# Attention with the values held in the array and the turned probabilities streamed, inverse row sums spread by matmul

## The chip, the cores and the metric

One core of a Trainium2 chip runs the whole program. The metric is device time in microseconds (us) of one execution. PE is TensorE's matmul, PEld its weight load, DVE is VectorE, ACT ScalarE, POOL GpSimd, SP SyncE.

## The reference, cut to what matters

The program is two layers on 16 sequences of 256 tokens with 128 features. Layer 0 is a recurrence gated by a mixture of 8 experts, layer 1 an attention gated by a mixture of 160 experts of which each token takes 8. Only the attention of layer 1 is changed. For each sequence, with 16 heads of 64:

```python
q, k, v = proj(wq, bq), proj(wk, bk), proj(wv, bv)      # (16 sequences, 16 heads, 256 tokens, 64)
scores = jnp.einsum('bhqd,bhkd->bhqk', q, k) * scale
attn = jax.nn.softmax(scores, axis=-1)
ctx = jnp.einsum('bhqk,bhkd->bhqd', attn, v)
ctx = ctx.transpose(0, 2, 1, 3).reshape(b, s, HEADS * HEAD_DIM)
return jnp.einsum('bsd,hd->bsh', ctx, wo) + bo
```

## The kernel before, in words

Every engine has its own program, written out by hand; engines wait for each other by counting semaphores, and each works off its instructions in order. The attention is cut in two halves of 8 sequences (`attend_half(0, 0)` and `attend_half(HB, 1)` on each engine). Between the halves run the 160 experts. During half 0 GpSimd scatters tokens into the experts' slots (L469) and VectorE finds the experts' weights (`weights_of`, L1377); during half 1 GpSimd gathers the experts' rows (L479) and VectorE adds them up (`add_row`, L1387 and L1390), four rows to a pair. SyncE starts loading the experts' slots only when all scatters have landed and the last output of half 0 is out (L399 to L403).

The unit of work in a half is a pair of heads, p; a sequence b has 8 pairs, j = 0 to 7. Head h = 2p + a, a = 0 or 1. Tokens lie in two chunks of 128, called i for queries and kc for keys. TensorE's program for a pair (`attend`, L963) interleaves three pairs:

1. `both_scores` (L911) of pair p, each score in three reduced-precision passes, the two heads on different halves of the array's rows; it waits for `qk_ready`.
2. `turn_probs` (L922) of the second head of pair p − 1: four transposes.
3. `values` (L933) of the first head of pair p − 1.
4. `turn_ctx` (L946) of pair p − 2: two transposes of the normalised context.
5. `qk_mm` (L887): q and k of pair p + 1.
6. `turn_probs` of the first head of pair p.
7. `values` of the second head of pair p − 1.
8. `v_mm_` (L900) of pair p + 1 and `project` (L953) of pair p − 2.

In `values` the turned probabilities (128 keys x 128 queries) are held in the array and the 64 columns of v stream, so that the context comes out with queries on the partitions:

```python
for i in range(2):
    for kc in range(2):
        last = nc.tensor.matmul(ps_ctx[:, P * i + HD * a:P * i + HD * a + HD],
                                probsT[:, a, kc, P * i:P * i + P],
                                v_sb[:, j % 2, kc, HD * a:HD * a + HD], start=(kc == 0), stop=(kc == 1))
```

VectorE's program for a pair (`attend`, L1442): both maxima (L1447), four `weights_of` or `add_row`, `probs_out` of the first head (L1416, copy L1421), `qk_low` of pair p + 1 (L1403, which raises `qk_ready`), `values_out` of pair p + 1 (L1412), once a sequence `output_out` (L1438), then `normalise` of pair p − 1: a reciprocal of the row sums (L1426) and a product (L1430) into `ctx_sb`. ScalarE (`attend`, L614): for each head two exponentials (L623) that also sum their rows; behind those of the first head `probs_out` of the previous head (L604), `ctx_out` (L612), the copy of the turned context into `ctxT`, and `qk_out` (L595, L596), the high parts of q and k.

The turned probabilities have one buffer for each a (`probsT[:, a]`). `pv_done` counts finished values, and both `probs_out` wait for it before they overwrite the buffer: `h - 1`, the values of head h − 2.

Of the kernel before, what the change touches and what calls it, by code (L numbers as in the profile page):

```python
# [54 lines left out]
def build(nc, x, gin_w, half_w, misc_w, cols, rows, b2, w1, b1, w2,  # L55
          attn_w, attn_cols, attn_rows, router, router_row, w_gate, w_down, shared_gate, shared_down,
          jcols, sel_w, iotas, out):
    with ExitStack() as ctx:
# [115 lines left out]
        rT = small[:, 0:E1]  # L174
# [25 lines left out]
        ctx_sb = sb("ctx_sb", [P, 2, P])  # L200
# [21 lines left out]
        ps_qk, ps_v, ps_s, ps_ctx, ps_o = ps_rec[0], ps_rec[1], ps_up, ps_t[0], ps_t[1]  # L222
# [90 lines left out]
        ctxt_done = sem("ctxt_done")  # L313
        ctxT_ready = sem("ctxT_ready")
# [29 lines left out]
        def _(sp):  # L344
# [31 lines left out]
            for dst, src in ((rT, router), (rrow, router_row), (sg_w[:, :], shared_gate),  # L376
# [108 lines left out]
        def _(act):  # L485
# [113 lines left out]
            def probs_out(h, waits):  # L599

                act.wait_ge(tr_done, h + 1)
                if waits:
                    act.wait_ge(pv_done, h - 1)
# [3 lines left out]
            def ctx_out(p, waits):  # L607

                act.wait_ge(ctxt_done, p + 1)
                if waits:  # L610
                    act.wait_ge(out_done, p)
                nc.scalar.copy(ctxT[:, :], ps_v[:, T:2 * T]).then_inc(ctxT_ready, 1)  # L612

            def attend(b, x, first):  # L614
                for j in range(PAIRS):
                    p = b * PAIRS + j
                    for a in range(2):
# [8 lines left out]
                        if a == 0:  # L626
# [4 lines left out]
                            if not (first and j < 2):  # L631
                                ctx_out(p - 2, not (first and j == 2))
# [4 lines left out]
            def attend_half(b0, x):  # L637
# [15 lines left out]
                for p in (b0 * PAIRS + HB * PAIRS - 2, b0 * PAIRS + HB * PAIRS - 1):  # L653
                    ctx_out(p, True)
# [42 lines left out]
        def _(pe):  # L697
# [154 lines left out]
            for n in range(NT):  # L852
# [3 lines left out]
                nc.tensor.matmul(ps_rec[n % 2][:, 0:E1], xnT[:, P * n:P * n + P], rT, start=True, stop=False)  # L856
# [43 lines left out]
            def v_mm_(b, j, p, x, ctx_before):  # L900
# [3 lines left out]
                if ctx_before:  # L904
                    pe.wait_ge(ctxT_ready, p - 2)
# [27 lines left out]
            def values(h, p, j, a, x, waits):  # L933
                pe.wait_ge(pt_copied[a], p + 1)
                pe.wait_ge(v_ready, p + 1 + x)
                if a == 0 and waits:
                    pe.wait_ge(normed, p)
                for i in range(2):
                    for kc in range(2):
                        last = nc.tensor.matmul(ps_ctx[:, P * i + HD * a:P * i + HD * a + HD],  # L940
                                                probsT[:, a, kc, P * i:P * i + P],
                                                v_sb[:, j % 2, kc, HD * a:HD * a + HD],
                                                start=(kc == 0), stop=(kc == 1))
                last.then_inc(pv_done, 1)

            def turn_ctx(p, last_v):  # L946
                pe.wait_ge(normed, p + 1)
# [625 lines left out]
```

## Time and profile before

| | |
|---|---|
| median of 3 runs | 2087.09 us (2076.97 to 2087.45) |
| profiled execution | 2087.71 us, span 2085.9 us |
| granted TensorE clock, mean | 0.938 |
| busy, share of the span | PE 87%, PEld 78%, DVE 61%, ACT 43%, POOL 30% |
| attention, half 0 and half 1 | about 939 to 1303 us and 1629 to 2059 us |

The span goes from the first to the last instruction of the profiled execution. Busy times are averages over stages with different limits; matmuls are pipelined and their ends are modelled, so that starts of successive matmuls tell more than their lengths. An f32 matmul shows as two records, one f32 transpose as one.

### The profile page before, as it was taken

The page shows a single profiled execution, that of the slowest core. Times are in us where ns is not written, and L with a number is a line of the kernel's source. Part 1 is how long each engine was busy: PE and PEld are TensorE (multiplying, and loading weights), DVE is VectorE, ACT ScalarE, POOL GpSimd, SP SyncE. Part 2 cuts the span into 40 slices and gives each one's busy share as a digit, 9 for nine tenths or more (in the row PEclk, how much of TensorE's full clock was granted, in tenths as well). Part 3 has the DMA queues.
Part 4 walks back from the last instruction along what each step waited for, and adds up shares of the span by engine and source line. Part 5 has one row for each costly group of instructions (what it writes and reads, how often), then busy time and mean ns, then how long its engine had stood idle before and what let it go on. Part 6 is the DMA issues. An engine that isn't in the chain of part 4 may idle for free.

```text
span 2085.9 us, 49857 instructions
## 1 busy us (share of the span) xinstructions
PE 1822.4 (87%) x14304; PEld 1626.6 (78%) x14390; DVE 1272.8 (61%) x4624; ACT 889.8 (43%) x2899; POOL 627.7 (30%) x661
## 2 busy tenths in 40 slices
PE   4789999999999999369999999688888988898886
PEld 3467999999997777239999998577777787787785
DVE  4444444455454434888888888344444677777776
ACT  2212444444442211415666665344444555555553
POOL 0065000000006400016677773000000555555551
PEclk9889999999999975669999999899999999999997
DMA  9511011111001100301111112444454211111111
GB/s 376 238 44 39 23 36 35 35 41 43 27 26 47 30 0 0 158 9 48 46 49 52 52 50 90 156 144 141 148 149 146 56 38 40 38 40 40 39 40 54
DMA packets 153498, 149.29 MB, mean 72 GB/s; under 512 B 16932, under 2 KB 134375, under 8 KB 153063
## 3 DMA queue, kind: packets, MB, share of 16 engines
q1 hardware_dynamic: 130820, 100.98, 14.6%
q0 software_dynamic: 21760, 46.18, 7.6%
q10 hardware_dynamic: 866, 1.51, 0.2%
q8 instruction: 24, 0.39, 0.1%
q14 instruction: 28, 0.22, 0.0%
HBM read 70.95 MB, written 77.66 MB: 71 GB/s over the span
## 4 chain that ended last, share of the span: by engine, by line
PE 66%; DMA 11%; DVE 10%; issue 8%; ACT 2%; POOL 2%; DVEq 1%; ACTq 0%; SPq 0%; POOLq 0%
DMA rows_g<-ys_dram,slot 10%; PE ps_y L735 7%; PE ps_up L1042 5%; PE ps_t L940 5%; PE ps_y L793 4%; PE ps_up L784 4%; PE ps_t L1053 4%; PE ps_up L916 3%; PE ps_y L929 3%; PE ps_t L753 3%; PE ps_rec L750 3%; PE ps_t L751 3%; PE ps_rec L748 3%; PE ps_rec L739 2%; PE ps_rec L884 2%
## 5 line engine op out<-in xcount | busy, mean ns | idle before, releaser
L479 POOL DMA_INDIRECT rows_g<-ys_dram,slot x256 | 242.9, 949 | 529.1 <-DMA ys_dram<-slots_y 347.3
L623 ACT ACTIVATE probs<-ps_up,negmax 128x256 f32<-128x256 f32 x512 | 241.2, 486 | 324.0 <-DVE negmax L1447 324.0
L469 POOL DMA_INDIRECT xs_dram<-xn_tok,slot x256 | 251.0, 981 | 316.4 <-DVE slot L1349 216.7
L940 PE MATMUL ps_t<-v_sb,probsT 128*128 128x64 f32 x2048 | 261.2, 271 | 2.2 <-DVE ctx_sb L1430 1.6
L940 PEld LDWEIGHTS ps_t<-v_sb,probsT 128*128 128x128 f32 x2048 | 252.7, 194 | 4.4 <-issue 4.2
L1206 DVE SCALAR_TENSOR_TENSOR mixn<-ps_rec,cols_sb,th_r 128x16 f32<-128x16 f32 x256 | 59.8, 233 | 244.8 <-PE ps_rec L750 142.8
L735 PE MATMUL ps_y<-zeros 128*128 128x512 bf16 x667 | 191.0, 381 | 1.8 <-issue 0.2
L1447 DVE TENSOR_REDUCE negmax<-ps_up 128x2 f32<-128x512 f32 x256 | 164.7, 685 | 32.1 <-PE ps_up L916 32.1
L916 PE MATMUL ps_up<-kT,qT 64*128 64x256 f32 x1536 | 128.8, 301 | 59.2 <-DVE kT L1403 58.0
L916 PEld LDWEIGHTS ps_up<-kT,qT 64*128 64x128 f32 x1536 | 102.7, 191 | 80.0 <-issue 58.5
L929 PE MATMUL ps_y<-misc,probs 128*128 128x128 f32 x1024 | 164.4, 284 | 0.7 <-ACT probs L623 0.5
L1042 PE MATMUL ps_up<-gate,slots_xT 128*128 x672 | 98.7, 291 | 54.8 <-issue 54.8
L521 ACT ACTIVATE th_r<-ps_rec 128x16 f32<-128x16 f32 x256 | 46.5, 182 | 219.2 <-PE ps_rec L748 219.1
L1042 PEld LDWEIGHTS ps_up<-gate,slots_xT 128*128 128x128 f32 x672 | 83.3, 193 | 70.4 <-issue 70.4
L739 PEld LDWEIGHTS ps_rec<-gin,misc 128*128 128x128 f32 x514 | 97.7, 190 | 46.4 <-DVE slot_to L1194 13.7
L1390 DVE SCALAR_TENSOR_TENSOR xn_tok<-rows_g,w,xn_tok 128x128 f32 (+1 forms) x224 | 78.7, 351 | 86.2 <-DMA rows_g<-ys_dram,slot 66.6
L929 PEld LDWEIGHTS ps_y<-misc,probs 128*128 128x128 f32 x1024 | 115.3, 144 | 18.9 <-ACT probs L623 1.6
L1495 DVE TENSOR_TENSOR hidT<-ps_y,rows_g 128x512 f32<-128x512 f32 x84 | 58.1, 692 | 114.0 <-PE ps_y L1026 114.0
L884 PE MATMUL ps_rec<-xr,w_high 128*128 128x256 f32 x520 | 112.2, 309 | 12.6 <-DVE xr L1396 12.6
L793 PE MATMUL ps_y<-w_sb,h_sb 128*128 128x128 f32 x640 | 110.5, 295 | 0.0
L623 ACT ACTIVATION_READ_ACCUMULATOR probs<-ps_up,negmax 128x1 f32 x512 | 110.2, 215 | 0.0
L784 PE MATMUL ps_up<-slots_xT,w_sb 128*128 128x256 f32 x320 | 108.5, 421 | 0.0
(241 smaller groups left out, 4393.5 us busy)
## 6 DMA issues: line engine op xcount, KB each, us to landing
xs_dram<-zeros SPq DMA_DIRECT2D x52, 512.0 KB, 11.2
slots_x<-xs_dram SPq DMA_DIRECT2D x88, 256.0 KB, 3.0
ys_dram<-slots_y SPq DMA_DIRECT2D x84, 256.0 KB, 2.5
slots_x<-xs_dram SPq DMA_DIRECT2D x41, 128.0 KB, 2.1
ys_dram<-slots_y SPq DMA_DIRECT2D x40, 128.0 KB, 1.8
gate<-w_gate SPq DMA_DIRECT2D x1, 5120.0 KB, 20.5
down<-w_down SPq DMA_DIRECT2D x1, 5120.0 KB, 15.2
w_sb<-w POOLq DMA_DIRECT2D x16, 256.0 KB, 4.8
```

Source lines behind the costliest of these rows:

```text
L469: nc.gpsimd.indirect_dma_start(xs_dram, bass.IndirectOffsetOnAxis(ap=slot[:, n, k:k + 1], axis=0), xn_tok[:, n, :], None).then_inc(scatter ...
L479: nc.gpsimd.indirect_dma_start(rows_g[:, i % 16, :], None, ys_dram, bass.IndirectOffsetOnAxis(ap=slot[:, i // TOPK1, i % TOPK1:i % TOPK1 + ...
L623: nc.scalar.activation(probs[:, a, i, :], ps_s[a][:, T * i:T * i + T], ACT.Exp, bias=negmax[:, a, i:i + 1], accum_out=sums[:, j % 4, i, a: ...
L735: nc.tensor.matmul(ps_y[:, 1, :], warm_b[:, 0:P], warm_b[:, 0:512], start=True, stop=True)
L784: nc.tensor.matmul(ps_up[j % 2][:, 0:256], w1_sb[:, wbuf, P * j:P * j + P], slots0_xT[:, :], start=True, stop=True).then_inc(up_ready, 1)
L793: last = nc.tensor.matmul(ps_y[:, 0, P * s:P * s + P], h_sb[:, j % 2, P * s:P * s + P], w2_sb[:, wbuf, j, :], start=(j == 0 and s == 0), s ...
L884: last = nc.tensor.matmul(dst, left[a_], right[b_], start=(k == 0), stop=(k == 2))
L916: last = nc.tensor.matmul(ps_s[a][:, T * i:T * i + T], qT[rows_a, j % 2, a_, P * i:P * i + P], kT[rows_a, j % 2, b_, :], start=(k == 0), s ...
L929: last = nc.tensor.transpose(ps_y[:, a, T * kc + P * i:T * kc + P * i + P], probs[:, a, i, P * kc:P * kc + P], ident)
L940: last = nc.tensor.matmul(ps_ctx[:, P * i + HD * a:P * i + HD * a + HD], probsT[:, a, kc, P * i:P * i + P], v_sb[:, j % 2, kc, HD * a:HD * ...
L1042: last = nc.tensor.matmul(ps_up[h][:, P * s:P * s + P], slots_xT[:, h, P * s:P * s + P], gate1[:, bass.ds(pairs[h][s] * P, P)], start=True ...
L1447: V.tensor_reduce(negmax[:, a, :], ps_s[a][:, :].rearrange("p (i t) -> p i t", i=2), AX_X, ALU.max, negate=True).then_inc(max_ready, 1)
```

## The change

`values` becomes `both_values`: the 64 columns of v of one head are held and the turned probabilities stream, 256 queries at a time. The context comes out turned, one head on partitions 0 to 63 and the other on 64 to 127, and need not be turned before `project`. It can't be normalised by a column per partition any more; so `turn_rsums` makes a matrix of the inverse sums that has the context's layout, by matmuls of the sums (one column, repeated 64 times) with the identity, ScalarE copies it out (`rsums_out`, in the place of `ctx_out`) and VectorE multiplies. The reciprocal moves from the end of VectorE's pair to behind its maxima. On TensorE, `project` stands ahead of `turn_rsums` and `qk_mm` now, and both heads' values stand together behind the transposes of the first head of pair p. `pv_done` counts once for a pair. (`rT`, before the name of the router's weights, is now that of the spread sums; the weights' new name is left out below, as are those of semaphores and of PSUM banks.)

```diff
@@ -197,7 +197,7 @@
-        ctx_sb = sb("ctx_sb", [P, 2, P])
+        rT = sb("rT_sb", [P, 2 * P])
@@ -600,16 +600,16 @@
-                    act.wait_ge(pv_done, h - 1)
+                    act.wait_ge(pv_done, (h - 1) // 2)
...
-            def ctx_out(p, waits):
-                act.wait_ge(ctxt_done, p + 1)
+            def rsums_out(p, waits):
+                act.wait_ge(rsums_turned, p + 1)
...
-                    act.wait_ge(out_done, p)
-                nc.scalar.copy(ctxT[:, :], ps_v[:, T:2 * T]).then_inc(ctxT_ready, 1)
+                    act.wait_ge(normed, p)
+                nc.scalar.copy(rT[:, :], ps_v[:, T:2 * T]).then_inc(rT_ready, 1)
             def attend(b, x, first):
@@ -628,8 +628,8 @@
-                            if not (first and j < 2):
-                                ctx_out(p - 2, not (first and j == 2))
+                            if not (first and j == 0):
+                                rsums_out(p - 1, not (first and j == 1))
@@ -650,8 +650,7 @@
-                for p in (b0 * PAIRS + HB * PAIRS - 2, b0 * PAIRS + HB * PAIRS - 1):
-                    ctx_out(p, True)
+                rsums_out((b0 + HB) * PAIRS - 1, True)
@@ -897,12 +896,12 @@
-            def v_mm_(b, j, p, x, ctx_before):
+            def v_mm_(b, j, p, x, rsums_before):
...
-                if ctx_before:
-                    pe.wait_ge(ctxT_ready, p - 2)
+                if rsums_before:
+                    pe.wait_ge(rT_ready, p - 1)
@@ -930,28 +929,32 @@
-            def values(h, p, j, a, x, waits):
-                pe.wait_ge(pt_copied[a], p + 1)
+            def both_values(p, j, x, waits):
+                for a in range(2):
+                    pe.wait_ge(pt_copied[a], p + 1)
...
-                if a == 0 and waits:
+                if waits:
...
-                for i in range(2):
-                    for kc in range(2):
-                        last = nc.tensor.matmul(ps_ctx[:, P * i + HD * a:P * i + HD * a + HD],
-                                                probsT[:, a, kc, P * i:P * i + P],
-                                                v_sb[:, j % 2, kc, HD * a:HD * a + HD],
+                for kc in range(2):
+                    for a in range(2):
+                        last = nc.tensor.matmul(ps_ctxT[HD * a:HD * a + HD, 0:T],
+                                                v_sb[:, j % 2, kc, HD * a:HD * a + HD], probsT[:, a, kc, :],
...
-            def turn_ctx(p, last_v):
-                pe.wait_ge(normed, p + 1)
+            def turn_rsums(p, last_v):
+                pe.wait_ge(recip_done, p + 1)
...
-                    last = nc.tensor.transpose(ps_v[:, T + P * i:T + P * i + P], ctx_sb[:, i, :], ident)
-                last.then_inc(ctxt_done, 1)
+                    for a in range(2):
+                        last = nc.tensor.matmul(ps_v[HD * a:HD * a + HD, T + P * i:T + P * i + P],
+                                                   rsums[:, i, a:a + 1].to_broadcast([P, HD]), ident,
+                                                start=True, stop=True)
+                last.then_inc(rsums_turned, 1)
             def project(p, j, b_out):
-                pe.wait_ge(ctxT_ready, p + 1)
+                pe.wait_ge(normed, p + 1)
@@ -972,18 +975,17 @@
                             turn_probs(h - 1, p - 1 + a, 1 - a, not (first and 2 * j + a - 1 < 2))
-                        if not early:
-                            values(h - 2, p - 1, (j - 1) % PAIRS, a, x, not (first and j == 1))
                         if a == 0:
-                            if not (first and j < 2):
-                                turn_ctx(p - 2, p + 1 + x)
-                            qk_mm(b + (j + 1) // PAIRS, (j + 1) % PAIRS, p + 1, x)
-                        else:
-                            v_mm_(b + (j + 1) // PAIRS, (j + 1) % PAIRS, p + 1, x, not (first and j < 2))
                             if not (first and j < 2):
                                 jo = (j - 2) % PAIRS
                                 project(p - 2, jo, None if first else b)
+                            if not early:
+                                turn_rsums(p - 1, p + 1 + x)
+                            qk_mm(b + (j + 1) // PAIRS, (j + 1) % PAIRS, p + 1, x)
+                        else:
+                            if not early:
+                                both_values(p - 1, (j - 1) % PAIRS, x, not (first and j == 1))
+                            v_mm_(b + (j + 1) // PAIRS, (j + 1) % PAIRS, p + 1, x, not early)
             def attend_half(b0, x):
@@ -994,11 +996,10 @@
                 turn_probs(2 * p - 1, p - 1, 1, True)
-                values(2 * p - 2, p - 1, PAIRS - 1, 0, x, True)
-                values(2 * p - 1, p - 1, PAIRS - 1, 1, x, True)
-                for q in (p - 2, p - 1):
-                    turn_ctx(q, p + 1 + x)
-                    project(q, q % PAIRS, None)
+                project(p - 2, PAIRS - 2, None)
+                turn_rsums(p - 1, p + 1 + x)
+                both_values(p - 1, PAIRS - 1, x, True)
+                project(p - 1, PAIRS - 1, None)
@@ -1408,7 +1409,7 @@
             def values_out(p, j, x, waits):
...
-                    dve.wait_ge(pv_done, p * 2 - 2)
+                    dve.wait_ge(pv_done, p - 1)
@@ -1417,20 +1418,23 @@
-                    dve.wait_ge(pv_done, h - 1)
+                    dve.wait_ge(pv_done, h // 2)
...
-            def normalise(p, j, waits):
-                dve.wait_ge(pv_done, p * 2 + 2)
+            def invert_sums(p, j, waits):
+                dve.wait_ge(exp_done, p * 4 + 4)
+                if waits:
+                    dve.wait_ge(rsums_turned, p)
                 V.reciprocal(rsums[:, :, :], sums[:, j % 4, :, :]).then_inc(recip_done, 1)
-                dve.wait_ge(recip_done, p + 1)
+            def normalise(p, waits):
+                dve.wait_ge(pv_done, p + 1)
+                dve.wait_ge(rT_ready, p + 1)
...
-                    dve.wait_ge(ctxt_done, p)
-                V.tensor_tensor(ctx_sb[:, :, :].rearrange("p i (a d) -> p (i a) d", a=2),
-                                ps_ctx[:, 0:2 * P].rearrange("p (k d) -> p k d", k=4),
-                                rsums[:, :, :].rearrange("p i a -> p (i a)").unsqueeze(2).to_broadcast([P, 4, HD]),
-                                ALU.mult).then_inc(normed, 1)
+                    dve.wait_ge(out_done, p)
+                V.tensor_tensor(ctxT[:, :], ps_ctxT[:, 0:2 * P], rT[:, :], ALU.mult).then_inc(normed, 1)
             def output_out(b):
@@ -1446,6 +1450,8 @@
+                    if not (first and j == 0):
+                        invert_sums(p - 1, (j - 1) % PAIRS, not (first and j == 1))
@@ -1459,7 +1465,7 @@
                         output_out(b - 1)
...
-                        normalise(p - 1, (j - 1) % PAIRS, not (first and j == 1))
+                        normalise(p - 1, not (first and j == 1))
             def attend_half(b0, x):
@@ -1469,7 +1475,8 @@
-                normalise(p - 1, (p - 1) % PAIRS, True)
+                invert_sums(p - 1, (p - 1) % PAIRS, True)
+                normalise(p - 1, True)
                 output_out(b0 + HB - 1)
...
```

## Rows read from the trace of the kernel before

**Rows 1.** Page: busy us by engine; costliest groups (busy, mean ns, idle before).
```profile
PE 1822.4 (87%) x14304; PEld 1626.6 (78%) x14390; DVE 1272.8 (61%) x4624; ACT 889.8 (43%) x2899; POOL 627.7 (30%) x661
...
L940 PE MATMUL ps_t<-v_sb,probsT 128*128 128x64 f32 x2048 | 261.2, 271 | 2.2 <-DVE ctx_sb L1430 1.6
```

**Rows 2.** Windows: scores of halves 0 and 1, an earlier stage; columns on top.
```profile
core 0: us, PE busy (x) PEld busy (x) DVE busy (x) ACT busy (x) POOL busy (x), PEclk, DMA share, GB/s
938.60:1291.30 352.70, 349.83 (x3245) 330.63 (x3245) 308.58 (x1018) 219.80 (x769) 243.41 (x250) 0.99 0.14 48
1632.30:2046.50 414.20, 358.52 (x3246) 337.91 (x3246) 306.01 (x767) 220.56 (x769) 235.76 (x249) 0.97 0.15 40
...
900.00:935.00 35.00, 18.70 (x93) 8.45 (x90) 32.95 (x132) 0.00 (x0) 6.77 (x6) 0.60 0.03 8
```

**Rows 3.** Timeline, TensorE, a pair: start, length, engine, line, operation, names, count.
```profile
1079.66 0.98 PE L916 MATMUL ps_up<-kT,qT 64*128 64x256 f32 x12
1080.57 0.66 PE L929 MATMUL ps_y<-misc,probs 128*128 128x128 f32 x4
1081.06 1.00 PE L940 MATMUL ps_t<-v_sb,probsT 128*128 128x64 f32 x8
1081.90 0.39 PE L950 MATMUL ps_rec<-misc,ctx_sb 128*128 128x128 f32 x2
1082.05 0.48 PE L884 MATMUL ps_rec<-xr,w_high 128*128 128x256 f32 x2
...
1082.84 0.60 PE L929 MATMUL ps_y<-misc,probs 128*128 128x128 f32 x4
1083.28 1.00 PE L940 MATMUL ps_t<-v_sb,probsT 128*128 128x64 f32 x8
1084.12 0.66 PE L907 MATMUL ps_rec<-aw,xb 128*128 128x128 f32 x4
1084.62 0.61 PE L958 MATMUL ps_t<-aw,ctxT 128*128 128x128 f32 x4
1085.18 0.39 PE L916 MATMUL ps_up<-kT,qT 64*128 64x256 f32 x2
```

**Rows 4.** Timeline, VectorE, the same pair; idle time and releaser in brackets.
```profile
1079.78 0.17 DVE L1426 RECIPROCAL rsums<-sums 128x4 f32<-128x4 f32 x1
1079.98 0.42 DVE L1430 TENSOR_TENSOR ctx_sb<-ps_t,rsums 128x256 f32<-128x256 f32 x1
1080.67 1.29 DVE L1447 TENSOR_REDUCE negmax<-ps_up 128x2 f32<-128x512 f32 x2 [0.27 <-PE ps_up L916]
1081.88 0.37 DVE L1377 SCALAR_TENSOR_TENSOR rows_g<-place,comb 128x160 f32 x1
...
1083.57 0.69 DVE L1421 COPY probsT<-ps_y 128x512 f32<-128x512 f32 x1 [0.39 <-PE ps_y L929]
1084.18 0.47 DVE L1403 SCALAR_TENSOR_TENSOR qT<-ps_rec,acols,qT 128x256 fp32r<-128x256 f32 x1
1084.57 0.47 DVE L1403 SCALAR_TENSOR_TENSOR kT<-ps_rec,acols,kT 128x256 fp32r<-128x256 f32 x1
```

**Rows 5.** Half 1: scores (timeline), VectorE's waits (total, times, longest), gathers (line's view).
```profile
1806.57 0.98 PE L916 MATMUL ps_up<-kT,qT 64*128 64x256 f32 x12 [0.98 <-DVE kT L1403]
...
DVE xn_tok L1390 <- DMA rows_g<-ys_dram,slot: 65.4, 65, 3.4
...
L479 POOL DMA_INDIRECT rows_g<-ys_dram,slot x256: 939/946/1097, 1624.8 to 2048.5; - x128
```

**Rows 6.** Timelines: 64 columns held, loads of one head's values, the scores' last passes.
```profile
1620.44 7.19 PE L1060 MATMUL ps_y<-xnT,sg_w 128*64 128x512 f32 x16
...
1080.95 0.97 PEld L940 LDWEIGHTS ps_t<-v_sb,probsT 128*128 128x128 f32 x8
...
1080.24 0.41 PE L916 MATMUL ps_up<-kT,qT 64*128 64x256 f32 x4
1080.35 0.29 PE L916 MATMUL ps_up<-kT,qT 64*128 64x256 f32 x2
```

**Rows 7.** Timeline, ScalarE, the same pair: its part of k.
```profile
1083.50 0.49 ACT L596 ACTIVATE kT<-ps_rec,acols 128x256 fp32r<-128x256 f32 x1
```

More of the change, by code:

```diff
@@ L173, in build @@
         small = rows_g[:, :, :].rearrange("p n d -> p (n d)")
-        rT = small[:, 0:E1]
+        router_sb = small[:, 0:E1]
         cnt_f, cnt_inc, cnt_even, first_odd = (small[:, E1 + E1 // 2 * k:E1 + E1 // 2 * (k + 1)] for k in range(4))
@@ L220, in build @@
         ps_r, ps_n, ps_zv, ps_rows = ps_rec[0], ps_rec[1], ps_t[0], ps_t[1]
-        ps_qk, ps_v, ps_s, ps_ctx, ps_o = ps_rec[0], ps_rec[1], ps_up, ps_t[0], ps_t[1]
+        ps_qk, ps_v, ps_s, ps_ctxT, ps_o = ps_rec[0], ps_rec[1], ps_up, ps_t[0], ps_t[1]
         x_loaded = [sem(f"x_loaded{c}") for c in range(4)]
@@ L312, in build @@
         normed = sem("normed")
-        ctxt_done = sem("ctxt_done")
-        ctxT_ready = sem("ctxT_ready")
+        rsums_turned = sem("rsums_turned")
+        rT_ready = sem("rT_ready")
         out_done = sem("out_done")
@@ L375, in _ @@
             sp.wait_ge(x0_in, 16 * (UNITS0 * E0 + 1))
-            for dst, src in ((rT, router), (rrow, router_row), (sg_w[:, :], shared_gate),
+            for dst, src in ((router_sb, router), (rrow, router_row), (sg_w[:, :], shared_gate),
                              (sd_w[:, :], shared_down), (aw[:, :, :], attn_w.rearrange("p (k n) -> p k n", k=4)),
@@ L855, in _ @@
                     pe.wait_ge(probs1_ready, n - 1)
-                nc.tensor.matmul(ps_rec[n % 2][:, 0:E1], xnT[:, P * n:P * n + P], rT, start=True, stop=False)
+                nc.tensor.matmul(ps_rec[n % 2][:, 0:E1], xnT[:, P * n:P * n + P], router_sb, start=True, stop=False)
                 nc.tensor.matmul(ps_rec[n % 2][:, 0:E1], ones_b[0:65, :], bias_b[0:65, :], start=False, stop=True) \
```

## The prediction

> **What bounds the kernel now.** I read the page first, for the span and the busy engines, then the two stages that the change touches, then one pair in each, engine by engine. TensorE is busy for 87% of 2085.9 us [rows 1], but only the two halves of the layer-1 attention are changed, and the share says nothing of them. In each half 64 pairs of heads pass. From the first scores of the first pair to those of the last, half 0 takes 352.7 us and half 1 414.1 us [rows 2]: 63 steps of 5.60 and of 6.57 us.
>
> In half 0 a usual pair takes 5.52 us (1079.66 to 1085.18), without a gap on TensorE [rows 3]. By the differences of starts its parts are: scores 0.91, turned probabilities of the previous head 0.49, values of its first head 0.84, turned context 0.15, projection of q and k 0.79, turned probabilities 0.44, values 0.84, projection of v 0.50, output projection 0.56. The same pair on VectorE [rows 4] shows a second bound of the same length. The copy of the turned probabilities (L1421) starts 0.73 after the start of their transposes, 0.29 after TensorE has gone on to the next work; 0.61 later come the two low parts of q and k (L1403), which end at 1085.04, and 0.14 later the next scores start. So the pair is a ring as well: scores, TensorE work up to the transposes, 0.29 + 0.61 + 0.86 + 0.14 = **1.90 us** through VectorE, scores. What is put into that ring lengthens every pair, even if TensorE has time to spare.
>
> In half 1 TensorE stands idle 0.98 us ahead of the scores, waiting for the same VectorE result, which comes late because VectorE waits 65.4 us for gathered rows [rows 5]. GpSimd issues 256 gathers from 1624.8 to 2048.5: 1.66 us each, four to a pair, 6.65 us. Half 1 is bound by gathers, and a pair there may grow by about 1 us at no cost.
>
> **The change, part by part.**
>
> *Values.* Eight f32 matmuls of 64 streamed columns become four of 256, with 64 columns held. An f32 matmul is two passes: 2048 for 128 pairs of 8 [rows 1]. Now 16 passes take 1.68 us, 0.105 each, of which the load of 128 columns is the larger part (the loads alone are busy 0.97 us per eight [rows 6]). The nearest row for the new form is L1060, 64 columns held, 512 streamed: 16 passes in 7.19 us, the last one 0.59 long, so 0.44 each [rows 6], and 0.22 for 256. Eight passes cost 1.76 us one after the other. But the two heads write different halves of the array's columns. For different halves of its rows the trace shows overlap: the scores start two by two, 0.12 us apart [rows 6], where one pass of q and k takes 0.13 [rows 3]. Four pairs would cost 0.88 us. Since the two passes of a matmul belong to the same half and stand side by side, I take the second pass of one head beside the first of the other, with starts in the order of issue as in every row here: five steps, **1.10 us**. That is nearest to the scores' overlap that the order allows; 0.88 and 1.76 stay as ends.
>
> *Turned sums.* The two transposes of the context (0.15) go; four f32 matmuls of 128 streamed columns come, eight passes of 0.11: 0.88 in a row, 0.44 paired, **0.55** taken on the same grounds.
>
> *Changes of tiling.* From the last pair of scores to the transposes the step is 0.22 instead of 0.12 [rows 3, 6]: 0.10 us. The sums and the values would each enter and leave such a form. Entering the sums falls into the wait named next, leaving the values is off the ring; leaving the sums and entering the values count: 0.20, with 0 as the other end.
> The Trainium skill says in TensorEngine Tiling (Array Packing), Key Properties, that a change of tiling mode drains TensorE, which speaks against short stretches in a form of their own. By that rule and by the row the sum is the same: the 0.10 us of the row is all that the drain costs here.
>
> *The reciprocal.* It moves ahead, behind both maxima of the pair, and the matmuls of the sums wait for it. The maxima start 1.01 after the scores' start and occupy VectorE until 2.22; with 0.17 for the reciprocal and 0.14 until TensorE goes on it is **2.53** [rows 4]. TensorE is there at 0.91 + 0.49 + 0.56 = 1.96 and stands for 0.57 us. Behind it in the queue are the projection of q and k, the next transposes, the values: the ring.
>
> *The values move into the ring.* Before, the first head's values of the previous pair run ahead of the transposes; so the copy L1421, which overwrites the turned probabilities that they read, never waits for them. Now both heads' values stand behind these transposes, and the copy waits for the new count of pv_done, p for head 2p: for all values of the pair before. The two low parts stand behind the copy on VectorE, and the next scores wait for those.
>
> *At no cost.* The product with the spread inverse sums is a 128x256 VectorE operation in the place of an equal one (0.42 [rows 4]). The ScalarE copy changes its source, not its size; ScalarE ends its k part at 1083.99 now, 4.33 after the scores' start [rows 7]; in the new order q and k leave TensorE at 2.53 + 0.65 + 0.79 = 3.97, so that part ends at about 5.1, while VectorE comes to it at 6.51 (3.97 + 0.44 + 1.20 + 0.29 + 0.61). The product waits for the values and for ScalarE's copy, and stands on VectorE behind the low parts and the v part, when both have long come. The output projection moves ahead; its input is ready when the pair begins. No DMA and no queue of SyncE or GpSimd moves; SyncE loads the experts' slots when half 0 is through, so what half 0 loses is lost.
>
> *Sum.* New ring: 2.53 + 0.55 + 0.10 (sums) + 0.79 (q, k) + 0.44 (transposes) + 0.10 + 1.10 (values) + 1.90 (VectorE) = **7.51 us**. TensorE's own work is 3.69 that stays + 1.65 + 0.20 = 5.54: no longer the bound. Half 0: (7.51 − 5.60) x 63 = 120 us. Half 1: (7.51 − 6.57) x 63 = 59 us; the gathers are then ahead. The tails lose one turn with its copy, some 1 us each. 120 + 59 − 2 = 177. The profiled execution took 2087.7 us (2085.9 and 1.8 around it), 0.6 from the median of 2087.09: about **2264 us**.
>
> **The rivals.**
>
> *No overlap.* Eight passes each: 2.53 + 0.88 + 0.79 + 0.44 + 1.76 + 1.90 = 8.30, with changes of tiling 8.50. 170 + 109 = 279 to 183 + 122 = 305 us: **2365 to 2390**. For it: no row has two column halves at once. Against it: the row halves do overlap.
>
> *All passes pair.* 0.44 and 0.88 with 0.20: 7.18, 100 + 38 − 2 = 136 us: **2223**; without changes of tiling 6.98, 2198. It needs the passes of one matmul to let the other head's go between.
> The Trainium skill, in TensorEngine Tiling (Array Packing), Performance Considerations, advises just this exchange of operands with column tiling where the streamed side is at most 64 wide, for a gain of two. By that rule the time would be this rival's 2223, still slower, since what is halved stands in the ring.
>
> *TensorE's work decides (faster).* If the maxima were done before TensorE needs the sums, and the copy did not find the values in its way, TensorE's sum would remain the bound of half 0: 3.69 + 0.55 + 1.10 = 5.34, and 5.01 if all pair; half 1 stays with its gathers. (5.60 − 5.34) x 63 = 16 us, with all pairing (5.60 − 5.01) x 63 = 37: **2050 to 2071**. It decides as soon as both waits end in under 0.1 us. Rows 4 speak against both.
>
> *Only the wait for the sums.* If the copy were free, the values leave the ring: 6.31, 45 us in half 0, none in half 1: **2131**.
>
> *The clock.* TensorE would be busy for some 5.5 of 7.5 us, 74%. Its granted clock was 0.97 in half 1 at 87%, and 0.60 in the stage ahead of half 0 at 53% [rows 2]. At 1.2 GHz the ring's passes (0.91 of scores, 0.65, 0.79, 0.44, 1.20) double: 4 us for each of 126 steps, if it never recovers **up to 2767**.
>
> **How the numbers follow.** Five-step overlap 0.42, none 0.23, all pair 0.14, the clock 0.07, faster rival 0.09, only the sums 0.05. The range, 2195 to 2395, takes in the first three, 0.79, from the cheapest to the dearest bound. Under 0.5% (10 us) this measurement can hardly tell from no change; the faster rival's 16 us may come out smaller, so of its 0.09 I give 0.03 to no change. Faster 0.06, same 0.03, slower 0.91.
>
> **What would show it.** Right: on TensorE a wait of about 0.6 us ahead of the sums, released by the reciprocal; the copy (L1421 before) waiting for the values' last pass; scores released by the low part of k in both halves; pairs of 7.5 us, nearly the same in both; VectorE no longer waiting for gathers. Values starting in fewer than eight separate steps of 0.22 tell overlap from none. Wrong: scores without idle time ahead of them in half 0, a copy released by the transposes, or half 1 still at 6.57.

## The result and the profile after

The changed kernel takes **2210.31 us** (median of 10 runs, 2206.40 to 2216.05) where the kernel before, on the same chip, takes 2087.27 (10 runs): a ratio of 1.0603 [1.0581, 1.0625], slower. The time lies in the range that was given, 54 us under the forecast of 2264 and 13 us under the rival "all passes pair", 2223. The profiled execution has a span of 2207.4 us, against 2085.9.

First the page of the changed kernel: busy time by engine, and four groups that answer to [rows 1] and to the change.

```profile
PE 1821.6 (83%) x14048; PEld 1488.4 (67%) x14134; DVE 1263.3 (57%) x4624; ACT 901.4 (41%) x2899; POOL 629.7 (29%) x661
...
L915 PE MATMUL ps_up<-kT,qT 64*128 64x256 f32 x1536 | 126.2, 297 | 129.4 <-DVE kT L1404 129.4
L1422 DVE COPY probsT<-ps_y 128x512 f32<-128x512 f32 x128 | 88.5, 691 | 212.1 <-PE ps_t L940 211.6
...
L940 PE MATMUL ps_t<-probsT,v_sb 128*64 128x256 f32 x1024 | 138.7, 392 | 0.0
...
L951 PE MATMUL ps_rec<-misc,rsums 128*64 128x128 f32 x1024 | 84.5, 286 | 54.5 <-DVE rsums L1429 54.5
```

TensorE's busy time is the same to 0.8 us. The group of the values fell from 261.2 [rows 1] to 138.7, and the sums came with 84.5; but the modelled ends of a group run into the next one, so these figures don't add up. By starts, the old values and the turned context took 0.84 + 0.15 + 0.84 = 1.83 us of a pair [rows 3], and the new values (1.02, and 0.09 for the longer step into them) and the sums (0.59) take 1.70 in the rows below. So TensorE has hardly less work than before. What grew is waiting, and three groups name it. The sums wait for the reciprocal (54.5 us), VectorE's copy of the turned probabilities waits for the values (211.6), the scores wait for the low part of k that VectorE makes behind that copy (129.4).

The windows of the two halves, first scores to last, with the columns of [rows 2]:

```profile
core 0: us, PE busy (x) PEld busy (x) DVE busy (x) ACT busy (x) POOL busy (x), PEclk, DMA share, GB/s
938.10:1384.60 446.50, 355.35 (x3122) 269.03 (x3122) 301.03 (x1020) 226.20 (x770) 243.20 (x250) 0.99 0.11 38
1725.20:2173.90 448.70, 358.20 (x3124) 271.36 (x3124) 305.10 (x768) 226.26 (x770) 240.13 (x251) 0.99 0.14 37
```

Half 0 went from 352.7 to 446.5 us, half 1 from 414.1 to 448.6 (by the starts of the first and last pair's scores): +93.8 and +34.5. The halves are equal now, a usual pair 7.10 us in both, so one bound holds in both, and it is neither TensorE's work nor the gathers. The clock is 0.99 in both; it has no part in it.

One usual pair of half 0 on TensorE, the view of [rows 3]:

```profile
1079.28 0.98 PE L915 MATMUL ps_up<-kT,qT 64*128 64x256 f32 x12 [1.01 <-DVE kT L1404]
1080.19 0.66 PE L928 MATMUL ps_y<-misc,probs 128*128 128x128 f32 x4
1080.68 0.61 PE L961 MATMUL ps_t<-aw,ctxT 128*128 128x128 f32 x4
1081.71 0.66 PE L951 MATMUL ps_rec<-misc,rsums 128*64 128x128 f32 x8 [0.42 <-DVE rsums L1429]
1082.30 0.50 PE L883 MATMUL ps_rec<-xr,w_high 128*128 128x256 f32 x2
...
1083.11 0.60 PE L928 MATMUL ps_y<-misc,probs 128*128 128x128 f32 x4
1083.64 1.08 PE L940 MATMUL ps_t<-probsT,v_sb 128*64 128x256 f32 x8
1084.66 0.71 PE L906 MATMUL ps_rec<-aw,xb 128*128 128x128 f32 x4
1086.38 0.98 PE L915 MATMUL ps_up<-kT,qT 64*128 64x256 f32 x12 [1.01 <-DVE kT L1404]
```

and the same pair on VectorE, the view of [rows 4]:

```profile
1080.29 1.29 DVE L1451 TENSOR_REDUCE negmax<-ps_up 128x2 f32<-128x512 f32 x2 [0.47 <-PE ps_up L915]
1081.49 0.17 DVE L1429 RECIPROCAL rsums<-sums 128x4 f32<-128x4 f32 x1
...
1084.78 0.69 DVE L1422 COPY probsT<-ps_y 128x512 f32<-128x512 f32 x1 [1.92 <-PE ps_t L940]
1085.38 0.47 DVE L1404 SCALAR_TENSOR_TENSOR qT<-ps_rec,acols,qT 128x256 fp32r<-128x256 f32 x1
1085.78 0.47 DVE L1404 SCALAR_TENSOR_TENSOR kT<-ps_rec,acols,kT 128x256 fp32r<-128x256 f32 x1
```

Read the two together, from one start of scores to the next: reciprocal ready 2.43, sums 0.59, q and k 0.81, transposes 0.53, values 1.02, release of the copy 0.12, copy 0.60, low parts 0.87, 0.13 until the scores: 7.10. No step lies beside another; TensorE stands still for 0.42 and 1.01 us of each pair.

Half 1 is no longer bound by its gathers. The view of the line with which VectorE adds the gathered rows names all that VectorE waits for ahead of it (us, times):

```profile
  DVE xn_tok L1391: 8.8, 56
  DVE xn_tok L1388: 4.4, 28
```

Both are its own earlier additions: the 65.4 us of waiting for gathered rows [rows 5] are gone.

After the last scores the kernel is 5.9 us shorter (2085.9 − 2046.5 = 39.4 before, 2207.4 − 2173.9 = 33.5 after). Most of it has nothing to do with the attention. The last 61 passes of the shared expert in TensorE's timeline, before,

```profile
2059.74 12.10 PE L1076 MATMUL ps_y<-sd_w,gate 64*128 64x128 f32 x61
```

and after:

```profile
2185.78 7.42 PE L1077 MATMUL ps_y<-sd_w,gate 64*128 64x128 f32 x61
```

The windows of these stretches say why, before,

```profile
2062.00:2075.00 13.00, 9.85 (x47) 9.55 (x45) 6.64 (x11) 4.41 (x7) 0.00 (x0) 0.50 0.01 3
```

and after:

```profile
2185.00:2194.00 9.00, 7.85 (x64) 7.44 (x64) 5.86 (x10) 4.42 (x7) 0.00 (x0) 1.00 0.01 2
```

The granted clock (the third column from the end) was 0.50 there before, the level of 1.2 GHz, and 1.00 after: 4.7 us. The account closes: 93.8 + 34.5 − 5.9 − 0.9 elsewhere = 121.5, the difference of the spans.

### The profile page after: what moved, and what is told of

The parts are those of the page before. It is cut to its first block, busy times and chain, and to the rows that moved or that the text cites. A ratio compares the mean times of both kernels' runs of the same rounds, so it can differ in the third digit from the quotient of the medians.

```text
span 2207.4 us, 49555 instructions
## 1 busy us (share of the span) xinstructions
PE 1821.6 (83%) x14048; PEld 1488.4 (67%) x14134; DVE 1263.3 (57%) x4624; ACT 901.4 (41%) x2899; POOL 629.7 (29%) x661
## 4 chain that ended last, share of the span: by engine, by line
PE 71%; DVE 14%; issue 11%; DVEq 2%; DMA 1%; ACT 0%; SPq 0%; ACTq 0%
PE ps_y L734 7%; PE ps_t L940 6%; PE ps_up L915 6%; PE ps_rec L883 5%; PE ps_up L1043 4%; PE ps_y L792 4%; PE ps_rec L951 4%; PE ps_up L783 4%; PE ps_t L1054 3%; DVE negmax L1451 3%; DVE kT L1404 3%; PE ps_y L928 3%; PE ps_t L752 3%; PE ps_t L750 3%; PE ps_rec L749 3%
## 5 line engine op out<-in xcount | busy, mean ns | idle before, releaser
L915 PE MATMUL ps_up<-kT,qT 64*128 64x256 f32 x1536 | 126.2, 297 | 129.4 <-DVE kT L1404 129.4
L1422 DVE COPY probsT<-ps_y 128x512 f32<-128x512 f32 x128 | 88.5, 691 | 212.1 <-PE ps_t L940 211.6
L940 PE MATMUL ps_t<-probsT,v_sb 128*64 128x256 f32 x1024 | 138.7, 392 | 0.0
L951 PE MATMUL ps_rec<-misc,rsums 128*64 128x128 f32 x1024 | 84.5, 286 | 54.5 <-DVE rsums L1429 54.5
L951 PEld LDWEIGHTS ps_rec<-misc,rsums 128*64 128x64 f32 x1024 | 53.5, 136 | 79.0 <-DVE rsums L1429 78.7
```

Source lines behind the costliest of these rows:

```text
L915: last = nc.tensor.matmul(ps_s[a][:, T * i:T * i + T], qT[rows_a, j % 2, a_, P * i:P * i + P], kT[rows_a, j % 2, b_, :], start=(k == 0), s ...
L940: last = nc.tensor.matmul(ps_ctxT[HD * a:HD * a + HD, 0:T], v_sb[:, j % 2, kc, HD * a:HD * a + HD], probsT[:, a, kc, :], start=(kc == 0), ...
L951: last = nc.tensor.matmul(ps_v[HD * a:HD * a + HD, T + P * i:T + P * i + P], rsums[:, i, a:a + 1].to_broadcast([P, HD]), ident, start=True ...
```

## The experiments

Ten kernels were run, each against the kernel before on its chip. There the kernel before took 2079.21 us (e1 to e4), 2087.91 (e5 to e8) and 2088.17 (e9, e10), so ratios are compared more safely than medians. The stages are worked out as above, from the starts of the first and the last of 64 pairs' scores in the timeline of the profiled execution.

| kernel | median us | ratio to the kernel before | half 0, us | half 1, us |
|---|---|---|---|---|
| before (profiled) | 2087.27 | | 352.7 | 414.1 |
| the change | 2210.31 | 1.0603 [1.0581, 1.0625] | 446.5 | 448.6 |
| e1, second buffer | 2113.87 | 1.0168 [1.0138, 1.0197] | 389.1 | 408.3 |
| e2, early reciprocal | 2149.25 | 1.0338 [1.0292, 1.0384] | 417.0 | 415.0 |
| e5, both | 2092.98 | 1.0031 [1.0013, 1.0048] | 358.8 | 417.0 |
| e7, old form, new place | 2195.88 | 1.0516 [1.0468, 1.0564] | 438.1 | 439.3 |
| e8, the same, a shorter wait | 2123.08 | 1.0167 [1.0128, 1.0206] | 388.8 | 414.8 |
| e3, head by head | 2215.62 | 1.0657 [1.0626, 1.0688] | 450.0 | 450.1 |
| e9, one column half | 2315.06 | 1.1089 [1.1043, 1.1136] | 501.6 | 499.9 |
| e4, sums by transposes | 2482.43 | 1.1941 [1.1904, 1.1978] | 581.0 | 580.9 |
| e6, e5 and e4 | 2160.63 | 1.0351 [1.0314, 1.0387] | 418.0 | 423.7 |
| e10, e5 and sums spread by ScalarE | 2072.41 | 0.9928 [0.9902, 0.9954] | 342.8 | 417.2 |

### e1: a second buffer for the first head's turned probabilities

The copy on VectorE writes the buffer that the values of the pair before the last have read, and so waits one pair less far.

```diff
+        probsT0 = [[probsT[:, 0, :, :], t.rearrange("p (c t) -> p c t", c=2)]
+                   for t in (small[:, 0:2 * T], gate1[:, 3 * NTOK // 2:3 * NTOK // 2 + 2 * T])]
...
-                                                v_sb[:, j % 2, kc, HD * a:HD * a + HD], probsT[:, a, kc, :],
+                                                v_sb[:, j % 2, kc, HD * a:HD * a + HD],
+                                                probsT[:, 1, kc, :] if a else probsT0[x][j % 2][:, kc, :],
...
-                V.tensor_copy(probsT[:, 0, :, :].rearrange("p c t -> p (c t)"), ps_y[:, 0, :]).then_inc(pt_copied[0], 1)
+                V.tensor_copy(probsT0[x][j % 2].rearrange("p c t -> p (c t)"), ps_y[:, 0, :]).then_inc(pt_copied[0], 1)
```

(`pv_done` is raised once ahead of the loop, and all its other waits by one.)

> The changed kernel with two buffers for the first head's turned probabilities, so that VectorE's copy waits for the values of two pairs ago. Theory (the values stand in the ring through that copy): values 1.02 us and the wait behind them leave the ring; a pair of half 0 falls from 7.10 to 2.43 + 0.59 + 0.81 + 0.44 + 0.29 + 0.60 + 0.87 + 0.13 = 6.16 us, half 1 goes back to its gathers at about 6.57; the time falls by 59 + 33 to about 2118 us. Rival (the values cost as TensorE work, the copy's wait is a symptom): pairs stay at 7.10, 2210 us.

Measured 2113.87 us. Half 0 falls by 57.4 us against the change, 0.91 a pair: nearly the values' 1.02. The wait for the reciprocal stays, as the sums' row in the timeline of TensorE shows:

```profile
1088.91 0.66 PE L954 MATMUL ps_rec<-misc,rsums 128*64 128x128 f32 x8 [0.42 <-DVE rsums L1433]
```

### e2: the reciprocal at the end of VectorE's pair

The reciprocal of pair p is made at the end of VectorE's program for p, ahead of the maxima of p + 1 and not behind them.

```diff
-                    if not (first and j == 0):
-                        invert_sums(p - 1, (j - 1) % PAIRS, not (first and j == 1))
...
+                    invert_sums(p, j, not (first and j == 0))
```

> The changed kernel with the reciprocal of a pair at the end of VectorE's own pair, so that the sums' matmuls of the next pair find it done. Theory (the wait for the reciprocal is in the ring): TensorE comes to the sums at 1.95 instead of 2.43 us after the scores' start, pairs of 6.62 us in both halves, about 2150 us. Rival (behind the wait TensorE waits for the exponentials anyway, or the ring closes elsewhere): about 2210 us.

Measured 2149.25 us. The sums start without a wait now, but the copy still waits for the values; from the timelines of TensorE and VectorE:

```profile
1079.96 0.66 PE L951 MATMUL ps_rec<-misc,rsums 128*64 128x128 f32 x8
...
1083.03 0.69 DVE L1422 COPY probsT<-ps_y 128x512 f32<-128x512 f32 x1 [1.45 <-PE ps_t L940]
```

Half 0 falls by 29.5 us, 0.47 a pair, a little more than the wait of 0.42.

### e5: both

Both edits above together.

> The changed kernel with two buffers for the first head's turned probabilities and the early reciprocal together. Theory (the two waits are the whole loss): the ring is 1.95 + 0.59 + 0.81 + 0.44 + 0.29 + 1.60 = 5.68 us, TensorE's work 5.5; half 0 about 5.68 against 5.60 before, half 1 bound by its gathers; about 2090 us, the same as before the change. Rival (the new operations themselves cost): 2118 us or more.

Measured 2092.98 us. In half 0 the two gains add up: 57.4 + 29.5 = 86.9, and 87.7 was measured. Of the 93.8 us that half 0 had lost, 6.1 are left, 0.1 a pair. The timeline of TensorE, one pair (the first head's probabilities lie in another tile now, `rows_g`, so that the two heads can be told apart):

```profile
1083.62 0.98 PE L917 MATMUL ps_up<-kT,qT 64*128 64x256 f32 x12
...
1085.56 0.66 PE L954 MATMUL ps_rec<-misc,rsums 128*64 128x128 f32 x8
...
1087.49 0.43 PE L942 MATMUL ps_t<-rows_g,v_sb 128*64 128x256 f32 x1
1087.50 0.43 PE L942 MATMUL ps_t<-probsT,v_sb 128*64 128x256 f32 x1
1087.76 0.38 PE L942 MATMUL ps_t<-rows_g,v_sb 128*64 128x256 f32 x1
1087.77 0.38 PE L942 MATMUL ps_t<-probsT,v_sb 128*64 128x256 f32 x1
...
1088.51 0.71 PE L908 MATMUL ps_rec<-aw,xb 128*128 128x128 f32 x4
1089.32 0.86 PE L917 MATMUL ps_up<-kT,qT 64*128 64x256 f32 x10
```

and VectorE's copy in it, released by the transposes, as before the change:

```profile
1087.71 0.69 DVE L1426 COPY probsT<-ps_y 128x512 f32<-128x512 f32 x1 [0.58 <-PE ps_y L930]
```

So the two waits were the whole loss of half 0 but for those 6 us. Why is the shorter form of the values no gain even now? From the projection of v to the next scores it is 0.81, where its four passes took 0.50 [rows 3]: TensorE has about 0.3 us to spare, its own work is some 5.4 us (5.70 − 0.3), and the ring through VectorE sets the 5.70. Ahead of q and k there stood the first head's values and the turned context in that ring, 0.99 [rows 3]; now there stand the output projection and the sums, 0.54 + 0.58 = 1.12.

### e7 and e8: the old values in the new place

The kernel before, with the old `values` of both heads moved behind the transposes of the first head. In e7 the copy on VectorE waits for both heads, as in the change, in e8 for the first alone.

```diff
-                        if not early:
-                            values(h - 2, p - 1, (j - 1) % PAIRS, a, x, not (first and j == 1))
+                        if a and not early:
+                            for a_ in range(2):
+                                values(p * 2 - 2 + a_, p - 1, (j - 1) % PAIRS, a_, x, not (first and j == 1))
...
-                    dve.wait_ge(pv_done, h - 1)
+                    dve.wait_ge(pv_done, h)
```

(The last two lines stand in e7 alone.)

> The kernel before, with the old form of the values, but both heads' values placed behind the transposes of the next pair's first head, and the copy waiting for both, as in the change. Theory (the place costs, not the form): the transposes wait for the exponentials at about 2.97 us after the scores' start, then 0.44 + 1.68 + 0.12 + 1.60: pairs of 6.8 us in both halves, about 2180 us. Rival (the form costs, TensorE's work is the bound): 5.5 and 6.57 us, about 2087 us.

> The same, but the copy waits for the first head's values alone, as it did before. Theory: 2.97 + 0.44 + 0.84 + 0.12 + 1.60, pairs of 5.97 us in half 0, half 1 unchanged, about 2112 us. Rival (TensorE's work is the bound): about 2087 us; if the wait for the count is not what holds the copy: as the kernel that waits for both, about 2180 us.

Measured 2195.88 and 2123.08 us, near what was expected of the place; usual pairs of half 0 take 6.99 and 6.16 us for 6.8 and 5.97. Without a single instruction of the new form the place alone costs 85.4 us in half 0. Letting the copy start at the first head's last pass gives back 49.3 of them. The copy's row in the timeline of VectorE, first e7:

```profile
1082.58 0.69 DVE L1422 COPY probsT<-ps_y 128x512 f32<-128x512 f32 x1 [1.86 <-PE ps_t L940]
```

then e8:

```profile
1079.68 0.69 DVE L1422 COPY probsT<-ps_y 128x512 f32<-128x512 f32 x1 [0.90 <-PE ps_t L940]
```

In both a new wait of 0.4 us stands on TensorE ahead of these transposes, for the exponentials, because the values that used to fill that time are gone from there. So the numbers are those of the place with all that it brings, not of the copy's wait alone.

### e3 and e9: what overlaps

e3 turns the loops of `both_values`, so that all of one head's passes stand before the other's. The prediction took starts in the order of issue; by that, little could overlap here. e9 keeps this order, and both heads write columns 0 to 63 of the array's output.

```diff
-                for kc in range(2):
-                    for a in range(2):
-                        last = nc.tensor.matmul(ps_ctxT[HD * a:HD * a + HD, 0:T],
+                for a in range(2):
+                    for kc in range(2):
+                        last = nc.tensor.matmul(ps_ctxT[0:HD, T * a:T * a + T],
```

(e3 has the loops alone, not the last line.)

> The changed kernel with the four matmuls of the values in the order of heads (both key chunks of the first head, then both of the second) instead of alternating. Theory (passes on different column halves run together only when they are issued side by side): the values grow from four steps of 0.22 us to seven or eight, 0.65 to 0.87 us more in each pair, 7.75 to 7.97 us, about 2292 to 2320 us. Rival (no overlap in the changed kernel, or overlap whatever the order): pairs stay at 7.10 us, 2210 us.

> Both heads' values are computed by the same half of the array's columns: the second head's go to the lower 64 partitions and the next 256 columns of the result, one head after the other. Left out: the second head's context is not put into its place, so the product and the projection read older numbers there. If the overlap comes from the two column halves, the eight passes start one by one, 0.22 us apart: 1.76 instead of 1.02 us, pairs of 7.8 to 7.95 us instead of 7.10, 2303 to 2320 us. Rival: a pass that holds 64 columns is simply short, or passes overlap whatever columns they write: the values stay at 1.0 us in four steps, pairs of 7.1, 2205 to 2216 us.

e3 came out at 2215.62 us, 5 us from the change (a usual pair takes 7.12 us for 7.10) and 76 us or more from the theory, which falls. The values take what they took; here the eight passes, and those that have started by 1086.90 and by 1087.40, in the timeline of TensorE:

```profile
1086.82 1.09 PE L940 MATMUL ps_t<-probsT,v_sb 128*64 128x256 f32 x8
...
1086.82 0.44 PE L940 MATMUL ps_t<-probsT,v_sb 128*64 128x256 f32 x2
...
1086.82 0.88 PE L940 MATMUL ps_t<-probsT,v_sb 128*64 128x256 f32 x6
```

They start two by two, six of them within 0.58 us. e9 differs from e3 in the column half alone, and there the eight stand one behind the other:

```profile
1079.09 1.94 PE L940 MATMUL ps_t<-probsT,v_sb 128*64 128x256 f32 x8
1080.96 0.71 PE L906 MATMUL ps_rec<-aw,xb 128*128 128x128 f32 x4
```

1.87 us up to the next work against 1.02, and 2315.06 us, as expected. So the overlap of these passes needs two column halves, and of the two orders in which the kernel wrote them either will do.

### e4, e6 and e10: the sums without eight passes

e4 makes the inverse sums 128x256 on VectorE, each repeated 64 times, and turns them by two full transposes, 0.19 us in the place of 0.59. e6 is e4 with the edits of e5.

```diff
-                V.reciprocal(rsums[:, :, :], sums[:, j % 4, :, :]).then_inc(recip_done, 1)
+                V.reciprocal(rsums_x[x].rearrange("p (k d) -> p k d", d=HD),
+                             sums[:, j % 4, :, :].rearrange("p i a -> p (i a)").unsqueeze(2).to_broadcast([P, 4, HD])) \
+                    .then_inc(recip_done, 1)
...
-                    for a in range(2):
-                        last = nc.tensor.matmul(ps_v[HD * a:HD * a + HD, T + P * i:T + P * i + P],
-                                                   rsums[:, i, a:a + 1].to_broadcast([P, HD]), ident,
-                                                start=True, stop=True)
+                    last = nc.tensor.transpose(ps_v[:, T + P * i:T + P * i + P], rsums_x[x][:, P * i:P * i + P], ident)
```

> The changed kernel with the inverse sums written out 64 times by the reciprocal (128x256 instead of 128x4) and turned by two full transposes instead of eight passes on half the columns. Theory (the sums' passes stand in the ring): their 0.59 us falls to about 0.22 to 0.28, the longer reciprocal gives back some 0.2; pairs of 6.9 us, about 2185 us. Rival (the sums' passes are hidden behind another wait, the longer reciprocal alone shows): 7.2 to 7.3 us, about 2230 us.

> The changed kernel with two buffers, the early reciprocal, and the inverse sums written out and turned by two transposes. Theory: ring 1.95 + 0.22 + 0.79 + 0.44 + 0.29 + 1.60 = 5.29 us, TensorE's work 5.1; half 0 about 20 us shorter than before the change, half 1 bound by its gathers; about 2065 us, faster than both kernels. Rival (VectorE becomes the bound of half 0 with the longer reciprocal, or the scores wait for exponentials): 2080 to 2090 us.

Both missed: 2482.43 and 2160.63 us. The expectations rest on a far shorter reciprocal of 256 columns than VectorE needs. The timeline of VectorE in e4 shows what it is:

```profile
1078.78 1.74 DVE L1426 RECIPROCAL rows_g<-sums 128x256 f32<-128x256 f32 x1
```

1.74 us against 0.17 for 4 columns: 6.2 ns a column. A row from another stage of the kernel before could have told: the view of its L1112 has 0.35 us for 32 columns.

```profile
L1112 DVE RECIPROCAL ln_rstd<-ln_std x2: 353/354/354, 27.0 to 865.1; 128x32 f32<-128x32 f32 x2
```

In e4 that stands in the ring, and TensorE waits 2.0 us for it; in e6 it stands on VectorE, which becomes the bound (6.50 us a pair). e4 lost more than that. Its granted clock was 0.891 in the mean and 0.86 in either half, and in many pairs the work behind the long wait runs for a time at half speed; such a pair in the timeline of TensorE, and the next one's values:

```profile
1255.84 0.44 PE L950 MATMUL ps_rec<-misc,rows_g 128*128 128x128 f32 x2 [2.01 <-DVE rows_g L1426]
...
1257.85 1.98 PE L940 MATMUL ps_t<-probsT,v_sb 128*64 128x256 f32 x8
...
1266.99 1.08 PE L940 MATMUL ps_t<-probsT,v_sb 128*64 128x256 f32 x8
```

e10 leaves the reciprocal at 4 columns. ScalarE spreads its result, and the two transposes take that, with both waits gone as in e5.

```diff
+            def widen_sums(p, x, waits):
+                act.wait_ge(recip_done, p + 1)
+                if waits:
+                    act.wait_ge(rsums_turned, p)
+                nc.scalar.copy(sums_x[x].rearrange("p (k d) -> p k d", d=HD),
+                               rsums[:, :, :].rearrange("p i a -> p (i a)").unsqueeze(2).to_broadcast([P, 4, HD])) \
+                    .then_inc(sums_wide, 1)
```

> Both waits are gone as in e5, and the eight passes of the sums are replaced by two full transposes of a tile in which ScalarE has spread each inverse sum over 64 columns. Theory: the eight passes of the sums, 0.6 us of TensorE, were all that kept e5 at the time of the kernel before; with two transposes of 0.2 us TensorE's work falls by about 0.4 us a pair, so a pair in half 0 takes about 5.3 us and half 1 falls back on its gathers at about 5.6: 2066 to 2076 us, a ratio of 0.99 to 0.995. Rival: VectorE is already as long as TensorE in a pair (5.6 us), or ScalarE's spreading comes ahead of the exponentials and delays them, with the transposes behind: then 2085 to 2095 us, a ratio of 1.000 to 1.004.

Measured 2072.41 us, 0.9928 [0.9902, 0.9954]: 0.7% faster than the kernel before, a small gain, with the whole interval under 1. From the timeline of TensorE, a pair of 5.36 us:

```profile
1076.60 0.98 PE L931 MATMUL ps_up<-kT,qT 64*128 64x256 f32 x12 [0.17 <-DVE kT L1419]
...
1078.44 0.38 PE L967 MATMUL ps_rec<-misc,rows_g 128*128 128x128 f32 x2
1078.58 0.48 PE L899 MATMUL ps_rec<-xr,w_high 128*128 128x256 f32 x2
...
1081.96 0.97 PE L931 MATMUL ps_up<-kT,qT 64*128 64x256 f32 x12 [0.17 <-ACT probs L638]
```

The sums take 0.14 in the place of 0.58, and since they stand in the ring, the pair is shorter, by 0.34 against e5. Half 0 is 9.9 us shorter than before the change and 16.0 shorter than in e5; half 1 is back at its gathers. Not all of the 16.8 us between the profiled spans of e10 and before is this step: 6.6 lie behind the last scores, where the clock of the shared expert's passes is 1.00 as after the change, and 3.6 ahead of the attention, where nothing was edited; half 1 takes 3.1 back. The two halves together make up 6.8 of the 16.8.

## Why the prediction came out as it did, point by point

**The ring and its two waits: borne out.** The prediction put two things into the ring, the wait of the sums for the reciprocal and the values ahead of the copy, and had the scores wait for the low part of k in both halves. The rows after show each with the releaser named. e2 and e1 take them away one by one, e5 together, and the gains add up. e7 shows that the values' place alone, without the new form, costs 85.4 of the 93.8 us of half 0, and e5 that the new form without the two waits costs 0.1 us a pair.

**One step fell, the five-step overlap, and two sizes were off: 7.51 predicted, 7.10 measured.** The 0.41 over 126 steps is 52 of the 54 us.

(1) *The five-step overlap.* The prediction let passes start in the order of issue, in five steps; e5 and e3 show starts in four pairs, whatever that order. One step less is 0.22 in the values and 0.11 in the sums. Some 0.05 of each come back, as the first of the four steps is longer (in e5's rows 0.27, then 0.21 and 0.22). By this alone the ring is 0.23 shorter, 0.17 of it in the values.

(2) *The reciprocal ready* at 2.53 is ready at 2.43: TensorE goes on 0.05 after its end and not 0.14, so its wait is 0.42 and not 0.57. 0.10.

(3) *The release of the copy*, taken as 0.29 from [rows 4], is 0.12 by the same reading, the time after TensorE has gone on. But that reading depends on what TensorE does next. Here are the last passes that the copy waits for, the transposes before the change, the old values in e7 and the new values after the change, from the timelines of TensorE:

```profile
1083.17 0.27 PE L929 MATMUL ps_y<-misc,probs 128*128 128x128 f32 x1
...
1082.20 0.28 PE L940 MATMUL ps_t<-v_sb,probsT 128*128 128x64 f32 x1
...
1084.35 0.38 PE L940 MATMUL ps_t<-probsT,v_sb 128*64 128x256 f32 x1
```

The copy starts 0.40, 0.38 and 0.43 after these (1083.57 [rows 4], 1082.58, 1084.78), nearly the same. What differs is the step to TensorE's next work: 0.11, 0.11 and 0.31, the last one out of the column halves. So leaving the values runs beside the release, as the prediction had it, and from the last pass to the copy its 0.22 + 0.29 = 0.51 became 0.43. 0.08.

What is left cancels: 0.23 + 0.10 + 0.08 = 0.41.

In the overlap it is the rival "all passes pair" that held, and its 2223 is nearer to the 2210 than the forecast. But part of that is luck: its ring of 7.18 lacked the 0.10 of the longer first steps and kept the 0.18 of terms (2) and (3) that didn't come. And that the time lies in the range says little for the five steps, as the range was laid to take in the rivals on both sides of them.

The Trainium skill, in TensorEngine Tiling (Array Packing), Performance Considerations, advises a swap of the operands with a column tiling of two where the streamed side is 64 wide, the rule on which that rival was weighed. The tiling of two gives nearly its factor here: 1.87 us without the second column half (e9), 1.02 with it, a factor of 1.83. The swap and the tiling together give less, a factor of 1.65, from the 1.68 of both heads' old values to 1.02. In the kernel's time that gain is hidden behind the two waits.
The Trainium skill says in TensorE: Matmul & The Clock Gate, Part 3 (Packing small matmuls), that matmuls start and end strictly in program order. By that the five steps would hold, and in e3 hardly anything could overlap. The rows of e3 differ: its passes start two by two, though one head's stand wholly before the other's in the program, and e9 shows that two passes of the same column half never start together. For the starts of these passes the measurement decides against strict order.

**Half 1.** Predicted +59 us from 6.57 to 7.51 a pair; +34.5 came, for the same 0.41. That the gathers would then be ahead held: VectorE waits for none.

**The tails.** Predicted −2, measured −5.9, of which 4.7 are the clock of the shared expert's last passes, which no step of the prediction touched.

**The rivals.** *No overlap* (2365 to 2390) is what e9 builds: 2315 even so, since only the values were put one behind the other there, while the sums still pair, and the release and reciprocal terms were too dear. *TensorE's work decides* is nearly e5, where both waits are gone: TensorE's own work is some 5.4 us there, near its 5.34, but the time is 2093 and not 2050 to 2071, since the ring through VectorE stays longer than that work (5.70). *Only the wait for the sums* is near e1: 2114 for 2131. *The clock* didn't fall in the changed kernel (0.99 in both halves); in e4, where TensorE stands still for 2 us in one piece, it was 0.86.

## What to carry to other kernels

Ask first whether an operation that is made faster stands in the chain from one round to the next, or would be put there. In this kernel the values of a pair became 0.66 us shorter (1.68 to 1.02); put ahead of a copy that the next round waits for, they cost 0.91 us of every pair (e1). What mended it was a second buffer for what is read late (57.4 us of half 0), and a small operation that another engine waits for moved to the end of the round before, not behind the round's long ones (29.5 us). With both, and with most of the new form's added passes taken out of the ring, the change turned from 6.0% slower to 0.7% faster, less than half of it in the attention's two halves.

And price an operation by a row of its own kind: a reciprocal is no copy, and 32 columns of one stood in the trace. Count a release from the pass that raises it, not from what the engine does next.

## What the runs showed of the hardware that was not expected

- f32 passes that hold 64 columns overlap in pairs on two column halves, in both of the orders that were run: 1.02 us for eight of 256 columns in e3 as in the change, and 1.87 on one half.
- VectorE's copy starts 0.38 to 0.43 us after the start of the last pass that it waits for in the three rows shown (a transpose, 64 and 256 streamed columns). The step of 0.31 and not 0.22 from the last pass on the column halves to TensorE's next work lies beside that time, not in it.
- VectorE's reciprocal takes 6.2 ns for each further column (1.74 us for 256, 0.35 for 32, 0.17 for 4), where a product of 256 columns takes 0.41 us in all.
- In e4 the granted clock was 0.86 in both halves, with TensorE idle 2 us at a time; in the change, idle 0.42 and 1.01 us a pair, and in e9, with its pairs of 7.95 us, it was 0.99. No run changes the length of the pause alone, so that it is the cause isn't shown.
